# Loading a layer's first two weight groups later in the DMA queue of a hybrid attention kernel

## The chip, the cores and the metric

The kernel runs on one core of a Trainium2 chip. Its time is the device time of one execution in microseconds (us); the number that counts is the median of several runs. The core has five engines that run their own instruction streams and meet at semaphores: TensorE (PE in the profile; PEld is its weight load), VectorE (DVE), ScalarE (ACT), GpSimd (POOL) and SyncE (SP), which here issues every DMA.

## The reference, cut to what matters

The input is 4 sequences of 512 tokens with 128 channels. Four blocks are added to it one after the other, each on a layer-normed copy: a chunked linear attention, a stack of six layers, a retention block, and the same stack of six layers again. Nearly all of the time lies in the two stacks:

```python
for i in range(DEPTH):                                        # 6 layers
    x = attn_layer(shift_tokens(x), Wqkv[i], q_scale[i], k_scale[i], Wo[i]) + x
    x = ffn_layer(shift_tokens(x), ln_g[i], ln_b[i], W1[i], b1[i], W2[i], b2[i]) + x

def attn_layer(x, Wqkv, qs, ksc, Wo):                         # 16 heads of 64
    q, k, v = split(x @ Wqkv)
    q, k = rotary(l2norm(q) * qs), rotary(l2norm(k) * ksc)
    attn = softmax(8 * q @ k.T, masked to a window of 32 and the window before it)
    return (attn @ v) @ Wo
```

## The kernel before, in words

A stack is `stage_ffn`, called for phase 0 and phase 1. It works in steps: one step is one sequence of 512 tokens in one layer, so a phase has 6 x 4 = 24 steps and the kernel 48. In a step the 16 heads go in four groups ("quads", g = 0 to 3) of four heads. The steps overlap: while a step (`cur`) projects and scores its own quads, the tail of the step before (`prev`: its last scores, its last values, its output projection and its feed-forward part) is woven in between. Every engine has its order of work written out by hand in a function `step`; nothing is reordered by a scheduler.

What one quad goes through:

- `project(g)` on TensorE (lines 621 to 628): queries and keys of the quad from the weights `wh[:, g]` and `wl[:, g]` (the high and the low part of the split float32 weights). It first waits on the semaphore `w_qkv[g]`, which three DMAs raise: `wh`, `wl` and the small `pa` (the q and k gains). Values are projected for two quads at once by `project_v(i)`: pair 0 uses quads 0 and 1 and waits on `w_qkv[1]`, pair 1 waits on `w_qkv[3]`. Results go round in three PSUM banks, so that a projection waits until ScalarE has read the bank three before it.
- `evacuate(g)` on ScalarE (lines 800 to 810): squares to `u`, scaled values to `ab[:, g % 2]`. Before its first bank it waits until the DMAs that read the same half of `ab` two quads earlier have landed (`k_dma`, `q_dma` of g - 2).
- norms: GpSimd adds squares, TensorE sums them (`norms(g)`), ScalarE takes the inverse root, VectorE (`normalise_keys`, line 978, which raises `rope_k`) and GpSimd (`normalise_queries`, line 932, which raises `rope_q`) apply it with the rotary tables.
- `keys(g)` and `queries(g)` on SP (lines 508 to 526): 8 and 4 DMAs that lay the keys and queries out for the scores, `kb` and `qb`.
- `scores(g)` on TensorE (line 663), maximum, exponential, sums and a transpose on VectorE and ScalarE (`turn_weights`, line 1002, which raises `p_tr`), `weights(g)` on SP (8 DMAs to `tb`), and `values(g)` on TensorE (line 684).

TensorE's step begins with `mask_scores(-1)`, two short matmuls, and then `project(0)`, `values(-3)`, `project_out(0)`, `norms(0)`, the first half of `project(1)`, `project_out(1)` and `scores(-1)`, where a negative number counts quads of the step before (-1 is its quad 3).

A layer's weights stay in SBUF for its four steps. SP replaces them in the loop over layers (`at` = 1 to 5 in each phase, so 10 times in the kernel): the step called with `next_layer=at` is the last one of a layer and loads `wh`, `wl` and `pa` of the next layer, quad by quad (`load_qkv`); the step called with `new_layer=at`, the one after, loads the output and feed-forward weights (`load_out`, `load_ff`). The semaphore `v_ready` counts projected value tiles: 4 for each pair, 8 in a step. SP's queue is in order: what stands behind a wait or behind an issue on SP goes after it.

Of the kernel before, what the change touches and what calls it, by code (L numbers as in the profile page):

```python
# [3 lines left out]
def build_hybrid(nc, x_in, tabs, wa, wb, wf, out):  # L4
# [18 lines left out]
    TILES = N // 128  # L23
# [7 lines left out]
    with ctx:  # L31
# [344 lines left out]
        v_ready, v_read = Signal("v_ready", 1, 2 * TILES), Signal("v_read", 1, 2 * TILES)  # L376
# [21 lines left out]
        w_out, w_ff = Signal("w_out", 16), Signal("w_ff", 64)  # L398
        GRANTED = [xs_done, x_hi, x_lo, n_ready, rope_q, rope_k, k_dma, q_dma, s_ready, s_sub, p_tr, t_dma, *o_ready, *o_read, x2, val_done]

        SP_USES = [(1, -1), (1, 0), (1, 1), (1, 3), *((4, c) for c in range(-2, 2)), (8, -4), (8, 0)]
        PE_USES = [(1, -1), (1, 0), (1, 2), (2, -2), (3, -5), (3, -4), (3, -3), (3, 0), *((4, c) for c in range(-4, 1)),
                    *((8, c) for c in (-12, -8, -7, -6, -5, -4, -3, -2, -1, 0)), *((16, c) for c in range(-15, 1)),
                    *((256, c) for c in range(-128, 65, 64)), *((512, c) for c in range(-640, 129, 128))]
# [7 lines left out]
        def stage_ffn(phase):  # L412
            scope = ExitStack()
            with scope:
# [51 lines left out]
                def _(sp):  # L466
# [4 lines left out]
                    def rows_of_layer(at):  # L471

                        return [at * QUADS + g for g in range(QUADS)] + [at]

                    def load_qkv(at, quads):

                        for g in quads:
                            for part, to in enumerate((wh, wl)):
                                sp.dma_start(to[:, g].bitcast(F32), split_w[bass.ds(at[g], 1), part].rearrange("l c (q n) -> (l c) q n", q=6)).then_inc(w_qkv[g].sem, 16)
                            sp.dma_start(pa[:, g], wf["pa"][bass.ds(at[QUADS], 1)].rearrange("l c n -> (l c) n")).then_inc(w_qkv[g].sem, 16)  # L480

                    def load_out(at):
                        sp.dma_start(wout[:, :, :], wf["wout"][bass.ds(at, 1)].rearrange("l (k p) n -> p (l k) n", p=128)).then_inc(w_out.sem, 16)

                    def load_ff(at):
                        sp.dma_start(w1[:, :], wf["w1"][bass.ds(at, 1)].rearrange("l c n -> (l c) n")).then_inc(w_ff.sem, 16)
                        sp.dma_start(w2[:, 0:2, :], wf["w2"][bass.ds(at, 1), 0:256].rearrange("l (k p) n -> p (l k) n", p=128)).then_inc(w_ff.sem, 16)
                        sp.dma_start(w2[0:FFC[2], 2, :], wf["w2"][bass.ds(at, 1), 256:FF].rearrange("l p n -> (l p) n")).then_inc(w_ff.sem, 16)
                        sp.dma_start(pf[:, :], wf["pf"][bass.ds(at, 1)].rearrange("l c n -> (l c) n")).then_inc(w_ff.sem, 16)
# [12 lines left out]
                    def step(s, prev, cur, new_layer=None, next_layer=None):  # L502
                        now = Steps(sp, s + 1, SP_USES)

                        if next_layer is not None:
                            layer_rows = [sp.snap(r) for r in rows_of_layer(next_layer)]

                        def keys(g):

                            sp.wait_ge(s_ready.sem, now.count(s_ready, g - 1))  # L510
                            sp.wait_ge(rope_k.sem, now.count(rope_k, g))
                            for h in range(HQ):
                                rows = slice(32 * h, 32 * h + 32)
                                for a in range(2):
                                    to = 64 * a + 32 * (h % 2)
                                    sp.dma_start(kb[to:to + 32, h // 2, h % 2, PAD:], ab[rows, g % 2, 2 + a, :]).then_inc(k_dma.sem, 16)

                        def queries(g):

                            sp.wait_ge(rope_q.sem, now.count(rope_q, g))  # L520
                            for pair in range(2):
                                if pair and g == 0:

                                    sp.wait_ge(x2.sem, now.count(x2, -3))
                                for a in range(2):
                                    sp.dma_start(qb[64 * a:64 * a + 64, pair, :], ab[64 * pair:64 * pair + 64, g % 2, a, :]).then_inc(q_dma.sem, 16)

                        def weights(g):

                            sp.wait_ge(o_ready[1].sem, now.count(o_ready[1], g - 1))  # L530
                            sp.wait_ge(p_tr.sem, now.count(p_tr, g))
                            for r in range(4):
                                rows = slice(32 * r, 32 * r + 32)
                                sp.dma_start(tb[rows, r], ptb[rows, 1]).then_inc(t_dma.sem, 16)

                                if r:
                                    sp.dma_start(tb[32 * r - 32:32 * r, r], ptb[rows, 0]).then_inc(t_dma.sem, 16)
                                else:
                                    sp.dma_start(tb[96:128, 4, 0:12], ptb[rows, 0, 4:16]).then_inc(t_dma.sem, 16)

                        col = N if not prev else sp.snap((s + 1) % B * N)

                        def next_tokens():

                            sp.wait_ge(x_lo.sem, now.count(x_lo, -1))
                            sp.dma_start(xs[0:64, :], zT[0:64, bass.ds(col, N)]).then_inc(xs_done.sem, 16)
                            sp.dma_start(xs[64:128, 1:N], zT[64:128, bass.ds(col, N - 1)]).then_inc(xs_done.sem, 16)

                        if cur:
                            keys(0)  # L550
                            queries(0)
                            next_tokens()
                        if prev:
                            weights(-1)
                        if cur:
                            keys(1)
                            queries(1)
                            weights(0)
                            if next_layer is not None:


                                sp.wait_ge(v_ready.sem, now.count(v_ready, TILES - 1))
                                load_qkv(layer_rows, range(1))
                            keys(2)
                            queries(2)
                            if next_layer is not None:
                                load_qkv(layer_rows, range(1, 2))
                            if new_layer is not None:
                                sp.wait_ge(wo_ready.sem, now.count(wo_ready, -1))
                                load_out(new_layer)  # L570
                            weights(1)
                            keys(3)
                            queries(3)
                            weights(2)
                            if next_layer is not None:

                                sp.wait_ge(v_ready.sem, now.count(v_ready, 2 * TILES - 1))
                                load_qkv(layer_rows, range(2, QUADS))
                            if new_layer is not None:
                                sp.wait_ge(x2.sem, now.count(x2, -1))  # L580
                                load_ff(new_layer)

                    def later_sequences(first, end):
                        with sp.Fori(1, end) as b:
                            step(first + b, True, True)

                    sp.wait_ge(zeroed, 2)
                    step(FIRST, False, True)
                    with sp.Fori(1, DEPTH) as at:
                        later_sequences(FIRST - B + at * B, B - 1)  # L590
                        step(FIRST - 1 + at * B, True, True, next_layer=at)
                        step(FIRST + at * B, True, True, new_layer=at)
# [742 lines left out]
```

## Time and profile before

| | us |
|---|---|
| median of 3 runs (lowest, highest) | 3502.45 (3499.11, 3505.93) |
| profiled execution, its own time | 3499.11 |
| its span in the profile | 3497.3 |

| engine | busy, us | share of the span |
|---|---|---|
| PE | 3165.8 | 91% |
| DVE | 2895.0 | 83% |
| ACT | 2273.7 | 65% |
| PEld | 1997.4 | 57% |
| POOL | 1808.8 | 52% |

The profile shows one execution. Busy time counts instructions that compute; SP has none, its issues are seen in the timeline. The 40 slices of the page show PE at 9 tenths or more in nearly all slices of the two stacks, the first from about 200 to 1760 us and the second from about 1900 to 3450 us. The page's granted clock of TensorE (PEclk, 1.00 is 2.4 GHz and 0.50 is 1.2 GHz) is 0.9 to 1.0 in them. Shares over the whole span say little about one place in the program, so the rows further down are taken from single steps. A step is named by the start of its `project(0)` on TensorE.

### The profile page before, as it was taken

How to read it: one execution, taken by the hardware profiler on the slowest of the kernel's cores; microseconds unless marked ns; L12 is line 12 of the kernel's file. 1: busy time of each engine (PE TensorE's matmuls, PEld its weight loads, DVE VectorE, ACT ScalarE, POOL GpSimd, SP SyncE). 2: the span in 40 equal slices, each digit the busy share in tenths (PEclk: the TensorE clock that was granted, in tenths of full speed). 3: DMA queues.
4: the chain of work that ended last, by engine and by line, in shares of the span. 5: the costliest groups of instructions: out<-in, count | busy, mean ns of one | idle time of the engine just before them, and what ended most of it. 6: DMA issues, size and time to landing. Idle time of an engine off the chain costs nothing. (4 is left out here: it accounts for less than half of the span.)

```text
span 3497.3 us, 71552 instructions
## 1 busy us (share of the span) xinstructions
PE 3165.8 (91%) x25368; PEld 1997.4 (57%) x25560; DVE 2895.0 (83%) x2723; ACT 2273.7 (65%) x3693; POOL 1808.8 (52%) x823
## 2 busy tenths in 40 slices
PE   5769999999999999999956899999999999999996
PEld 3536655655656666666533566666666566566563
DVE  4559988988988988988924899898898898898994
ACT  1147776766766776777712677677777777777773
POOL 5535555555555555555500555555565555555551
PEclk8789999999999999999977999999999999999998
DMA  5444454454454554554411445445445445445442
GB/s 183 160 116 101 111 135 107 116 127 109 115 130 107 122 124 104 122 127 108 99 34 66 101 104 140 114 97 144 109 103 141 110 105 140 105 111 137 111 111 60
DMA packets 273778, 399.12 MB, mean 114 GB/s; under 512 B 75836, under 2 KB 104248, under 8 KB 273720
## 3 DMA queue, kind: packets, MB, share of 16 engines
q1 hardware_dynamic: 273720, 398.48, 46.4%
q8 instruction: 20, 0.33, 0.0%
q14 instruction: 38, 0.31, 0.0%
HBM read 66.34 MB, written 19.92 MB: 25 GB/s over the span
## 5 line engine op out<-in xcount | busy, mean ns | idle before, releaser
L927 POOL TENSOR_TENSOR f_w<-f_w,f_ab 128x1024 f32<-128x1024 f32 x192 | 554.9, 2890 | 568.2 <-DVE f_w L964 568.2
L923 POOL TENSOR_TENSOR f_u<-f_u 128x512 f32<-128x512 f32 x384 | 582.0, 1530 | 464.0 <-ACT f_u L809 464.0
L932 POOL TENSOR_TENSOR f_ab<-f_w,f_rn 128x1024 f32<-128x1024 f32 x192 | 588.3, 3064 | 321.8 <-DVE f_rn L974 310.7
L809 ACT ACTIVATE f_u<-ps 128x512 f32<-128x512 f32 x768 | 466.6, 608 | 162.9 <-PE ps L628 84.9
L810 ACT ACTIVATE f_ab<-ps,f_pa 128x512 f32<-128x512 f32 x768 | 540.8, 704 | 1.2
L964 DVE TENSOR_TENSOR f_w<-f_ab,f_tan 128x1024 f32<-128x1024 f32 x384 | 498.9, 1340 | 4.6 <-POOL f_ab L932 4.6
L626 PE MATMUL ps<-f_xh,f_wh 128*128 128x512 f32 x768 | 384.2, 500 | 118.3 <-ACT f_ab L810 100.6
L684 PE MATMUL ps<-f_tb,f_v 128*64 128x160 f32 (+1 forms) x6144 | 446.9, 299 | 18.4 <-DMA f_tb<-f_pt 17.1
L684 PEld LDWEIGHTS ps<-f_tb,f_v 128*64 128x64 f32 x6144 | 400.2, 139 | 107.7 <-issue 105.0
L663 PEld LDWEIGHTS ps<-f_kb,f_qb 128*32 128x32 f32 x12288 | 351.2, 117 | 161.4 <-issue 128.3
L821 ACT ACTIVATE ps<-ps 128x512 f32<-128x512 f32 x384 | 204.6, 574 | 359.2 <-PE ps L645 359.2
L663 PE MATMUL ps<-f_kb,f_qb 128*32 128x128 f32 x12288 | 409.5, 290 | 24.5 <-DMA f_qb<-f_ab 24.5
L645 PE MATMUL ps<-f_u,f_ones 128*128 128x512 f32 x768 | 371.0, 605 | 9.1 <-DVE f_ones L1074 6.5
L699 PE MATMUL ps<-f_ot,f_wout 128*128 128x512 f32 x768 | 366.5, 600 | 1.7 <-DVE zT L1062 1.7
L984 DVE TENSOR_REDUCE f_mx<-ps 128x16 f32<-128x1024 f32 x192 | 233.3, 1215 | 140.1 <-PE ps L663 139.2
L827 ACT ACTIVATE f_p<-f_p 128x1024 f32<-128x1024 f32 x192 | 203.2, 1058 | 198.6 <-DVE f_p L987 198.6
L993 DVE TENSOR_REDUCE f_rs<-f_p 128x16 f32<-128x1024 f32 x192 | 233.4, 1216 | 116.5 <-ACT f_p L827 116.5
L978 DVE TENSOR_TENSOR f_ab<-f_w,f_rn 128x1024 f32<-128x1024 f32 x192 | 310.6, 1618 | 6.6
L628 PE MATMUL ps<-f_xh,f_wl 128*128 128x512 f32 x768 | 308.8, 402 | 0.0
L627 PE MATMUL ps<-f_xl,f_wh 128*128 128x512 f32 x768 | 307.7, 401 | 0.0
L999 DVE TENSOR_TENSOR f_p<-f_p,f_rs 128x1024 f32<-128x1024 f32 x192 | 280.6, 1462 | 1.8
L626 PEld LDWEIGHTS ps<-f_xh,f_wh 128*128 128x128 f32 x768 | 147.6, 192 | 233.4 <-ACT f_ab L810 138.4
(169 smaller groups left out, 5034.2 us busy)
## 6 DMA issues: line engine op xcount, KB each, us to landing
f_kb<-f_ab SPq DMA_DIRECT2D x1536, 64.0 KB, 2.0
f_qb<-f_ab SPq DMA_DIRECT2D x768, 128.0 KB, 2.4
f_tb<-f_pt SPq DMA_DIRECT2D x1344, 64.0 KB, 2.0
f_wh<-split_w SPq DMA_DIRECT2D x48, 384.0 KB, 3.3
f_wl<-split_w SPq DMA_DIRECT2D x48, 384.0 KB, 3.5
a_w_raw<-wqkv SPq DMA_DIRECT2D x24, 384.0 KB, 4.0
split_w<-a_w_hi SPq DMA_DIRECT2D x24, 384.0 KB, 2.3
split_w<-a_w_lo SPq DMA_DIRECT2D x24, 384.0 KB, 2.8
```

Of the source, the lines that this page charges most:

```text
L626: nc.tensor.matmul(bank("qk", g, i), wh[:, g, i, :], xh[:, :], start=True, stop=False)
L645: last = nc.tensor.matmul(ps[:, NO[i], :], ones[:, :], u[:, 2 * i + 1, :], start=True, stop=True)
L663: last = nc.tensor.matmul(ps[rows, SS[tile // 2], c0:c0 + 128], qb[:, pair, w0:w0 + WIN], kb[:, pair, :, w0:w0 + 2 * WIN], start=False, st ...
L684: last = nc.tensor.matmul(ps[rows, NO[pair], 128 * tile:128 * tile + WIN * windows], v[:, tile, d0:d0 + 64], tb[:, 0:windows, tile * HQ + ...
L699: last = nc.tensor.matmul(f, wout[:, 2 * g + i, :], ot[:, 2 * g + i, :], start=g + i == 0, stop=g + i == QUADS)
L809: nc.scalar.activation(u[:, i, :], bank("qk", g, i), ACT.Square).then_inc(sq_done.sem, 1)
L810: nc.scalar.activation(ab[:, g % 2, i, :], bank("qk", g, i), ACT.Identity, scale=pa[:, g, i:i + 1]).then_inc(qk_read.sem, 1)
L923: nc.gpsimd.tensor_tensor(u[:, 2 * i + 1, :], u[:, 2 * i, :], u[:, 2 * i + 1, :], ALU.add).then_inc(sq_sum[i].sem, 1)
L927: nc.gpsimd.tensor_tensor(w[:, 0:2, :], w[:, 0:2, :], ab[:, k % 2, 0:2, :], ALU.add).then_inc(q_sum.sem, 1)
L932: nc.gpsimd.tensor_tensor(ab[:, k % 2, 0:2, :], w[:, 0:2, :], rn[:, 0:1, :].broadcast_to([128, 2, N]), ALU.mult).then_inc(rope_q.sem, 1)
L964: nc.vector.tensor_tensor(w[:, a:4:2, :], ab[:, k % 2, 1 - a:4:2, :], tan2[:, a:a + 1, :].broadcast_to([128, 2, N]), ALU.mult).then_inc(tu ...
L978: nc.vector.tensor_tensor(ab[:, k % 2, 2:4, :], w[:, 2:4, :], rn[:, 1:2, :].broadcast_to([128, 2, N]), ALU.mult).then_inc(rope_k.sem, 1)
```

## The change

Only SP's order in the last step of a layer changes, and one wait in it. Before, the weights of quad 0 were loaded after `weights(0)`, behind a wait for the step's first four value tiles, and those of quad 1 after `queries(2)`. Now both are loaded together after `keys(3)` and ahead of `queries(3)`, behind a wait for all eight value tiles. The weights of quads 2 and 3 stay behind `weights(2)`. The wait that they had moves up with the block, to the same count. The list `SP_USES` loses the entry of the count that is no longer waited for.

```diff
-        SP_USES = [(1, -1), (1, 0), (1, 1), (1, 3), *((4, c) for c in range(-2, 2)), (8, -4), (8, 0)]
+        SP_USES = [(1, -1), (1, 0), (1, 1), (1, 3), *((4, c) for c in range(-2, 2)), (8, 0)]
...
                             weights(0)
-                            if next_layer is not None:
-
-
-                                sp.wait_ge(v_ready.sem, now.count(v_ready, TILES - 1))
-                                load_qkv(layer_rows, range(1))
                             keys(2)
                             queries(2)
-                            if next_layer is not None:
-                                load_qkv(layer_rows, range(1, 2))
                             if new_layer is not None:
                                 sp.wait_ge(wo_ready.sem, now.count(wo_ready, -1))
                                 load_out(new_layer)
                             weights(1)
                             keys(3)
+                            if next_layer is not None:
+
+
+                                sp.wait_ge(v_ready.sem, now.count(v_ready, 2 * TILES - 1))
+                                load_qkv(layer_rows, range(2))
                             queries(3)
                             weights(2)
                             if next_layer is not None:
 
-                                sp.wait_ge(v_ready.sem, now.count(v_ready, 2 * TILES - 1))
                                 load_qkv(layer_rows, range(2, QUADS))
```

SP in the last step of a layer, before the change, from `keys(2)` back to what stands ahead of it and on to the DMA after it (`f_kb` is filled by `keys`, `f_qb` by `queries`, `f_tb` by `weights`; ISA and REGISTER_ALU rows compute addresses and counts):

```order
L562 ISA
L479 ISA
L479 DMA f_wh<-split_w 128x768
L479 ISA
L479 DMA f_wl<-split_w 128x768
L480 ISA
L480 DMA f_pa<-pa 128x4
L516 DMA f_kb<-f_ab 32x512 x8
L526 DMA f_qb<-f_ab 64x512 x4
L479 ISA
L479 DMA f_wh<-split_w 128x768
```

These were the weights of quad 0 ahead of `keys(2)` and the first of quad 1 behind `queries(2)`; none of these weight rows stands here any more.

SP at the end of the same step, before the change, from `keys(3)` to the first of `weights(2)`:

```order
L510 REGISTER_ALU
L516 DMA f_kb<-f_ab 32x512 x8
L526 DMA f_qb<-f_ab 64x512 x4
L534 DMA f_tb<-f_pt 32x512
L539 DMA f_tb<-f_pt 32x384
```

And the same place after the change:

```order
L516 DMA f_kb<-f_ab 32x512 x8
L569 REGISTER_ALU
L479 ISA
L479 DMA f_wh<-split_w 128x768
L479 ISA
L479 DMA f_wl<-split_w 128x768
L480 ISA
L480 DMA f_pa<-pa 128x4
L479 ISA
L479 DMA f_wh<-split_w 128x768
L479 ISA
L479 DMA f_wl<-split_w 128x768
```

The six weight DMAs of quads 0 and 1 now stand between `keys(3)` and `queries(3)` (the sixth, `f_pa` of quad 1, and then `f_qb`, follow the last row). SP has 647 rows before and after. The other engines run the same instructions in the same order.

## Rows read from the trace of the kernel before

**Rows 1.** Page, first part: busy time, share of the span and instructions.

```profile
PE 3165.8 (91%) x25368; PEld 1997.4 (57%) x25560; DVE 2895.0 (83%) x2723; ACT 2273.7 (65%) x3693; POOL 1808.8 (52%) x823
```

**Rows 2.** Windows by step: from:to, us, busy (count) of each engine, PEclk, DMA.

```profile
393.20:454.80 61.60, 60.08 (x515) 38.15 (x519) 57.71 (x54) 46.14 (x76) 35.81 (x16) 1.00 0.54 131
588.70:650.30 61.60, 60.06 (x515) 38.13 (x519) 57.79 (x54) 46.18 (x76) 35.83 (x16) 1.00 0.46 105
...
454.80:520.40 65.60, 61.53 (x516) 39.27 (x519) 56.48 (x54) 46.28 (x76) 35.71 (x16) 0.97 0.53 131
711.90:778.80 66.90, 62.76 (x516) 40.16 (x519) 56.48 (x54) 46.30 (x76) 35.72 (x16) 0.95 0.52 129
...
sum 660.80, PE 619.12 PEld 395.66 DVE 564.66 ACT 462.78 POOL 357.09; mean PE 61.91 PEld 39.57 DVE 56.47 ACT 46.28 POOL 35.71
...
520.40:588.70 68.30, 61.95 (x516) 39.66 (x519) 56.49 (x54) 46.31 (x76) 35.70 (x16) 0.95 0.44 103
```

**Rows 3.** Timeline of SP's issues about a layer's end: start, us, what.

```profile
434.91 0.59 SPq L537 DMA_DIRECT2D f_tb<-f_pt  x1
435.79 0.36 SPq L479 DMA_DIRECT2D f_wh<-split_w  x1
...
436.87 0.33 SPq L480 DMA_DIRECT2D f_pa<-pa  x1
...
456.88 4.94 SPq L516 DMA_DIRECT2D f_kb<-f_ab  x8
461.86 2.51 SPq L526 DMA_DIRECT2D f_qb<-f_ab  x4
...
469.66 0.42 SPq L479 DMA_DIRECT2D f_wh<-split_w  x1
...
472.21 0.38 SPq L480 DMA_DIRECT2D f_pa<-pa  x1
472.78 2.41 SPq L516 DMA_DIRECT2D f_kb<-f_ab  x4
```

**Rows 4.** Timeline of PE in the step from 454.8: start, us, what, [idle before].

```profile
454.80 0.50 PE L626 MATMUL ps<-f_xh,f_wh 128*128 128x512 f32 x1
...
466.89 1.95 PE L663 MATMUL ps<-f_kb,f_qb 128*32 128x128 f32 x64
...
483.37 0.50 PE L626 MATMUL ps<-f_xh,f_wh 128*128 128x512 f32 x1 [3.35 <-ACT f_ab L810]
```

**Rows 5.** Timeline of DVE (first row) and of ACT, the same step.

```profile
467.29 2.00 DVE L978 TENSOR_TENSOR f_ab<-f_w,f_rn 128x1024 f32<-128x1024 f32 x1
...
482.14 0.60 ACT L809 ACTIVATE f_u<-ps 128x512 f32<-128x512 f32 x1 [2.48 <-DMA f_qb<-f_ab]
```

**Rows 6.** DMA view, `f_pa` issued at 436.87, 727.81, 472.21: us to landing last.

```profile
f_pa<-pa SPq DMA_DIRECT2D x1, 2.0 KB, 3.3
...
f_pa<-pa SPq DMA_DIRECT2D x1, 2.0 KB, 3.9
...
f_pa<-pa SPq DMA_DIRECT2D x1, 2.0 KB, 6.4
```

**Rows 7.** Windows right after a PE idle gap; columns as in rows 2.

```profile
208.00:210.80 2.80, 2.80 (x7) 2.22 (x8) 0.00 (x0) 1.08 (x2) 0.00 (x0) 0.50 0.97 371
...
551.20:555.60 4.40, 4.37 (x59) 3.43 (x63) 0.00 (x0) 3.17 (x6) 3.01 (x3) 0.51 0.43 100
...
740.50:746.70 6.20, 6.20 (x70) 4.66 (x71) 0.91 (x1) 3.15 (x6) 4.83 (x3) 0.50 0.30 71
```

**Rows 8.** Timeline of SP at the loop's end, phase 0, then phase 1.

```profile
536.94 0.36 SPq L489 DMA_DIRECT2D f_pf<-pf  x1
540.65 4.32 SPq L516 DMA_DIRECT2D f_kb<-f_ab  x7
...
2242.68 0.35 SPq L489 DMA_DIRECT2D f_pf<-pf  x1
2243.90 1.15 SPq L516 DMA_DIRECT2D f_kb<-f_ab  x2
```

## The prediction

> **What bounds the kernel now.** I read the page's first part, then windows cut at each start of `project(0)`, then the timelines of SP and PE about one change of layer. PE leads on the page [rows 1]. The windows say how close it is to the limit: a step that has no loads, and one that carries only the two early weight loads, take the same 61.60 us, and PE is busy for 60.06 to 60.08 of them at the full clock [rows 2]. The reader is to see two things there. PE has about 1.5 us of idle time in a step, so a pause of PE goes into the time almost one for one. And the two loads that the change moves cost nothing where they stand.
>
> The steps that are longer are those just after a change of layer: 65.60 and 66.90 us, and 660.80 us for all ten of this kind [rows 2]. The cause is SP's queue. The keys of the new step's quad 0 are ready when `normalise_keys` ends at 467.29 + 2.00 = 469.29 [rows 5], but SP is then still at `weights(2)` and the six weight DMAs of quads 2 and 3, and issues them at 472.78 [rows 3], 3.5 us late. `queries(0)` follows late, ScalarE waits for its landing [rows 5], holds the bank, and PE stands for 3.35 us [rows 4]. The step after that pays in the same way for `load_ff`, 68.30 us [rows 2]; it isn't touched.
>
> **What is removed.** The early loads: 393.20 to 454.80 with them is as long as 588.70 to 650.30 without. Taking them away from the middle of the step gives 0. The removed wait is behind values that were long projected; it gives 0 as well.
>
> **What is added: a wait at the head of the next layer.** `project(0)` of the new layer waits on `w_qkv[0]`. PE reaches it at 454.80 [rows 4]. The loads that raise that semaphore are now queued behind `keys(3)`, which SP begins at 456.88, since it needs the quad's keys, and ends when `queries(3)` starts, at 461.86 [rows 3]. So PE is at the wait 7 us before SP can issue the load. The step's end on PE doesn't depend on it, so the stop is in full:
> - first weight issue, 461.86 plus 0.3 for the register work that lies ahead of it (434.91 + 0.59 to 435.79 in the old place): 462.1.
> - `pa`, the last of the three, 1.08 us behind it (435.79 to 436.87) [rows 3]: 463.2.
> - its landing: 3.3 us at best and 3.9 in other places where one quad's set is first in line; 6.4 where a set stands behind another quad's [rows 6]. Quad 0's set is first here, so I take 3.6: 466.8.
> - stop of PE: 466.8 - 454.8 = 12.0 us. Bounds 11.7 and 14.8.
>
> The value wait that now stands ahead of the block costs 0: all eight tiles are projected before `scores(2)`, and `keys(3)` already waits for these scores.
>
> **Clock after the stop.** Granted clock in the rows right behind PE's pauses is 0.50 to 0.51 (1.2 GHz) for 2.8, 4.4 and 6.2 us [rows 7]. What that costs is what a late step has beyond its pause: 4.0 - 3.35 = 0.65 and, with the longer stretch, 5.3 - 3.35 = about 1.95 [rows 2, 4]. I take the middle, 1.3; bounds 0.65 and 3.1 (half of 6.2).
>
> The Trainium skill ("TensorE: Matmul & The Clock Gate", section on HAM oscillation) prices a stretch at the low clock at half its length. On the 4.4 us stretch that would be 2.2 instead of 1.3 and the sum 97 instead of 88; that the low clock follows a pause, this trace shows.
>
> **What is given back.** In the new step everything starts 12 us later, SP doesn't. The block is six issues, 2.9 us long (469.66 to 472.59) [rows 3]. It pushes `queries(3)`, `weights(2)` and the loads of quads 2 and 3 back by about 3.1 us, so SP is through at 472.6 + 3.1 = 475.7. The new step's quad 0 keys are ready at 469.3 + 12.0 + 1.3 = 482.6. SP waits for them for 7 us instead of being 3.5 late, and the whole excess of this kind of step goes: 660.8 - 10 x 61.6 = 44.8 us, 4.5 for each. The cover of the moved issues is the same stop: `scores(-1)`, the first reader of `queries(3)`, moves from 466.89 [rows 4] to about 479, while the last of `queries(3)` is issued by 467.6 (2.5 us from 465.1); `weights(2)` and the weights of quads 2 and 3 are read later still. Without the stop these 3.1 us would come on top of the 3.5. VectorE and GpSimd also run their backlog down during the stop, which can be worth a little of PE's 1.5 us of idle time; I count 0 and keep 1.0 in the bounds.
>
> **Sum.** 12.0 + 1.3 - 4.5 = 8.8 us for each change of layer. There are ten (five in each phase; the first layer's load is not moved): 88 us. The profiled execution took 3499.1 with a span of 3497.3, so it would be 3587. It was the lowest of three runs, 3.3 below the median, and against the median of 3502.5 the forecast is 3590. With each term at its bound: 11.7 + 0.65 - 4.5 - 1.0 = 6.9, and 12.6 (landing at 4.2) + 3.1 - 4.5 = 11.2, so 3571 to 3614.
>
> The Trainium skill ("DMA: Bandwidth & Descriptors", section on the anatomy of one DMA, a fit for descriptors that GpSimd writes) gives 2.0 us plus the bytes at 436 GB/s. For a set of 768 KB that is an estimate of 3.8 us from the first issue, where the rows here make it 1.1 + 3.6 = 4.7; by the page the sum would be 79.
>
> **The rivals.**
> 1. *The weights of quad 1 slow quad 0's down.* Six transfers stand close together behind eight key DMAs. If the first set lands as the second one does at 472.21, 6.4 us [rows 6], the stop is 14.8, the sum (14.8 + 1.3 - 4.5) x 10 = 116 and the time 3618. Against it: 727.81 is the first of such a pair and lands in 3.9.
> 2. *Nothing is given back.* If the keys of quad 0 were late for another reason than SP's queue, the new step would keep its 4.5: 133 us, 3635. Against it stands SP's last issue right ahead of 472.78 [rows 3].
> 3. *The other side: the queue gets lighter and that decides.* The six issues leave the middle of the step and the late keys come in time, 4.5 us for each layer, so 3502 - 45 = 3457. This decides from the point where stop and clock together cost less than 4.5 us, which wants the weights landed by 458, before `keys(3)` has even been issued. Only an order in the program other than the one read here would do that.
> 4. *No change*, stop and relief equal: the same condition, with 4.5 for 13.3.
> 5. *Code loading on SP.* After the loop's last issue SP goes back to its top. In phase 0 the next issue comes 3.35 us after the last one's end (537.30 to 540.65), in phase 1 0.87 us (2243.03 to 2243.90) [rows 8], with the same instructions. The change shifts code only inside the loop and keeps the row count, so I expect no difference; if one phase changed its kind, that is 4 x 2.5 = 10 us to either side. It sits in the range.
>
> **How the numbers follow.** The forecast has 0.83, rival 1 0.08, rival 2 0.05, rivals 3 and 4 0.02 each. The range leaves out the far ones and holds the bounds of the sum, with a few us for rival 5 at the low end: 3568 to 3616. Faster by over 0.2% (about what a measurement of this kernel tells from no change) 0.02, within 0.2% 0.02, slower 0.96.
>
> **What would show it.** Ten windows from the last `project(0)` of a layer to the next should be about 73.6 us instead of 61.6, each with one PE pause of 12 us ahead of `project(0)` put down to a DMA of `f_pa` or `f_wl`; before, no such pause stands inside a phase. The steps that follow should fall from 66.1 on average to about 62.9 and lose the 3.35 us pause at line 626, and SP's `keys(0)` there should wait for VectorE. The steps after those should stay at 65 to 69. Landing of quad 0's `pa` should read 3.3 to 4.2. It is wrong if the pause is much shorter than 11 us (then the weights came earlier than SP's queue lets them), if the following step keeps its pause, or if the time comes out below 3560.

## The result: 96 us slower, and the profile after

| | before | after |
|---|---|---|
| median, us | 3502.86 | 3598.92 |
| lowest to highest (4 runs each) | 3499.11 to 3505.93 | 3585.8 to 3599.8 |
| profiled execution, own time | 3499.11 | 3594.74 |
| its span | 3497.3 | 3593.0 |

The ratio is 1.0267, with a 95% interval from 1.0249 to 1.0284. Forecast were 3590 us and a range from 3568 to 3616.

The page of the kernel after. First the busy times, which answer to [rows 1]:

```profile
PE 3163.0 (88%) x25368; PEld 1992.0 (55%) x25560; DVE 2902.4 (81%) x2723; ACT 2277.0 (63%) x3693; POOL 1805.2 (50%) x823
...
PEclk8779999999999999999977999999999999999998
```

The engines run the same number of instructions as before and their busy times differ by 7.4 us at most; PE's is 3 us lower. The 96 us are waiting, and the list of PE's waits (us in total, times, longest) says for what:

```profile
PE ps L623 <- DMA f_pa<-pa: 137.8, 12, 14.2
PE ps L623 <- ACT f_ab L807: 77.0, 51, 6.1
```

Line 623 is line 626 of before (the file is three lines shorter). Twelve waits for the small gain table `pa`, the last of quad 0's three DMAs: ten at the layers' heads, 120.4 us in all, and one at the start of each phase, which was there before. In the second row stands what is left of the waits for a bank; it was 100.6 us before. So PE has gained ten waits and lost part of another kind, as the prediction had it.

Windows of the last and of the first step of a layer, cut at each start of `project(0)`; the columns are those of [rows 2], shown are the first two of the ten and the sum of the ten:

```profile
397.80:473.90 76.10, 60.44 (x516) 38.16 (x519) 64.29 (x60) 46.96 (x76) 39.13 (x17) 0.92 0.48 116
668.40:741.80 73.40, 60.31 (x515) 38.09 (x518) 64.17 (x60) 46.85 (x76) 39.17 (x17) 0.95 0.46 110
...
sum 739.20, PE 603.73 PEld 381.19 DVE 642.21 ACT 469.00 POOL 391.61; mean PE 60.37 PEld 38.12 DVE 64.22 ACT 46.90 POOL 39.16
...
473.90:537.60 63.70, 62.17 (x514) 39.79 (x518) 50.33 (x47) 45.91 (x75) 31.68 (x15) 0.96 0.49 123
741.80:804.80 63.00, 61.47 (x515) 39.39 (x519) 50.36 (x47) 45.65 (x75) 31.67 (x15) 0.97 0.54 137
...
sum 633.80, PE 618.47 PEld 395.93 DVE 503.58 ACT 457.72 POOL 316.85; mean PE 61.85 PEld 39.59 DVE 50.36 ACT 45.77 POOL 31.68
```

The account of the 95.7 us by which the span grew: the ten last steps of a layer went from 616.0 to 739.2 (+123.2), the ten first steps from 660.8 to 633.9 (-26.9, [rows 2] against the last row above), all the rest together by -0.6. PE's busy time in the last steps is 60.4 on average, 0.3 above a plain step; in the first steps it is 61.8, because part of it runs at the low clock.

One head of a layer in the timelines, SP first and PE second (start, us, what, idle before):

```profile
461.52 4.94 SPq L516 DMA_DIRECT2D f_kb<-f_ab  x8
466.73 0.36 SPq L479 DMA_DIRECT2D f_wh<-split_w  x1
...
467.81 0.33 SPq L480 DMA_DIRECT2D f_pa<-pa  x1
...
481.48 0.54 SPq L534 DMA_DIRECT2D f_tb<-f_pt  x1
...
488.27 0.33 SPq L479 DMA_DIRECT2D f_wh<-split_w  x1
...
490.11 4.95 SPq L516 DMA_DIRECT2D f_kb<-f_ab  x8
...
473.86 0.79 PE L623 MATMUL ps<-f_xh,f_wh 128*128 128x512 f32 x1 [14.15 <-DMA f_pa<-pa]
...
479.15 2.29 PE L681 MATMUL ps<-f_tb,f_v 128*64 128x160 f32 x32
```

`keys(3)` ends at 466.46, the weights follow at 466.73 and PE starts at 473.86, when `pa` has landed. This is the longest of the ten stops (11.4 to 14.15, mean 12.0). The row at 481.48 is `weights(2)`: it starts not behind `queries(3)`, at about 472.4, but only when the values at 479.15 are done. More on that below.

### The profile page after: what moved, and what is told of

It reads as the page before. It is cut to its first block and busy times, and to the rows that moved or that the text cites. A ratio compares the mean times of both kernels' runs of the same rounds, so it can differ in the third digit from the quotient of the medians.

```text
span 3593.0 us, 71552 instructions
## 1 busy us (share of the span) xinstructions
PE 3163.0 (88%) x25368; PEld 1992.0 (55%) x25560; DVE 2902.4 (81%) x2723; ACT 2277.0 (63%) x3693; POOL 1805.2 (50%) x823
## 5 line engine op out<-in xcount | busy, mean ns | idle before, releaser
L660 PEld LDWEIGHTS ps<-f_kb,f_qb 128*32 128x32 f32 x12288 | 339.6, 114 | 155.0 <-issue 123.7
L660 PE MATMUL ps<-f_kb,f_qb 128*32 128x128 f32 x12288 | 395.3, 283 | 23.9 <-DMA f_qb<-f_ab 23.9
```

The lines of the kernel that those rows point to most:

```text
L660: last = nc.tensor.matmul(ps[rows, SS[tile // 2], c0:c0 + 128], qb[:, pair, w0:w0 + WIN], kb[:, pair, :, w0:w0 + 2 * WIN], start=False, st ...
```

## The experiments

The table holds what the traces of all kernels show for the ten changes of layer. "Last" and "first" are the sums over the ten last and the ten first steps of a layer (a plain step is 61.6, ten are 616), "stop" is PE's mean idle time ahead of `project(0)`, "low clock" the mean time at 1.2 GHz within the first step. All in us.

| kernel | median | last | first | stop | low clock |
|---|---|---|---|---|---|
| before | 3502.9 | 616.0 | 660.8 | none | 4.8, behind the pause inside |
| after | 3598.9 | 739.2 | 633.9 | 12.0 | 4.2 |
| quad 0 early | 3515.8 | 616.1 | 670.0 | none | 3.4, behind the pause inside |
| quad 1 early | 3598.5 | 741.7 | 637.5 | 12.3 | 5.1 |
| ahead of keys(3) | 3505.7 | 652.6 | 631.9 | 3.4 | 3.9 |
| behind queries(3) | 3619.6 | 763.7 | 631.7 | 14.5 | 3.8 |
| all weights in the stop | 3594.6 | 737.5 | 632.4 | 11.9 | 3.9 |
| filler in the stop | 3589.2 | 736.3 | 618.0 | filled | 0.3 |
| its control | 3612.4 | 738.4 | 636.1 | 11.8 | 4.7 |
| before, quads 2 and 3 early | 3459.1 | 616.1 | 616.2 | none | 0 |
| and ff later | 3442.8 | 615.9 | 615.9 | none | 0 |
| and SP without loops | 3406.2 | 616.1 | 616.2 | none | 0 |

### Which of the two loads: quad 0 back, or quad 1 back

Quad 0's load returns to its old place, quad 1's stays behind `keys(3)`:

```diff
                             weights(0)
+                            if next_layer is not None:
+                                sp.wait_ge(v_ready.sem, now.count(v_ready, TILES - 1))
+                                load_qkv(layer_rows, range(1))
...
                             keys(3)
                             if next_layer is not None:
                                 sp.wait_ge(v_ready.sem, now.count(v_ready, 2 * TILES - 1))
-                                load_qkv(layer_rows, range(2))
+                                load_qkv(layer_rows, range(1, 2))
```

> Quad 0's weights go back to their old place in the middle of the step, quad 1's stay between keys(3) and queries(3). Theory (the stop is project(0) waiting for quad 0's load, queued behind keys(3)): the stop at the head of the new layer is gone. project(1) in turn waits for quad 1, landed about 3.5 us after PE reaches it, but that pause lies inside the time that the late keys(0) cost anyway; keys(0) comes 1.5 us later than in the kernel before, since three issues are still in its way. So about 67 us for the first step of a layer and 61.6 for the last, about 15 us above the kernel before: 3518 us (3508 to 3535). Rival (loads at the end of the step cost by their number, or through queries(3) behind them, whichever quad they are): about half of the loss, 3550 us.

Measured: 3515.76 us, ratio to before 1.0029 (1.0017 to 1.0042). The stop at the head is gone. PE now stops inside the first step, at `project(1)`; this is the row of PE's timeline:

```profile
472.25 0.79 PE L627 MATMUL ps<-f_xh,f_wh 128*128 128x512 f32 x1 [3.13 <-DMA f_pa<-pa]
```

The first steps sum to 670.0, 9 us more than before, though each has a pause of about 3 us at this place. The pause for a bank later in the step, 3.4 us and more before, has shrunk to between 0.8 and 2.1. That confirms that a pause there lies inside the time that the late `keys(0)` costs anyway.

The other half, quad 1 back at its old place and quad 0 behind `keys(3)`:

```diff
                             queries(2)
+                            if next_layer is not None:
+                                sp.wait_ge(v_ready.sem, now.count(v_ready, TILES - 1))
+                                load_qkv(layer_rows, range(1, 2))
...
                             keys(3)
                             if next_layer is not None:
                                 sp.wait_ge(v_ready.sem, now.count(v_ready, 2 * TILES - 1))
-                                load_qkv(layer_rows, range(2))
+                                load_qkv(layer_rows, range(1))
```

> The other half: quad 1's weights at their old place, quad 0's between keys(3) and queries(3). Theory: the stop of PE stays at about 12 us for each layer, since the first DMA of quad 0 is issued at the same time as in the changed kernel, and the late keys are still made up for: 3590 to 3600 us, within 10 us of the changed kernel. Rival (six transfers close together slow quad 0's landing, as at the first change of layer, 7.0 us): the landing is never above 4.2 us and the time is 5 to 15 us below the changed kernel. Rival (number of issues): 3550 us.

Measured: 3598.54 us, ratio 1.0272 (1.0255 to 1.029), the same as the whole change. The stop is 12.3 on average, from 11.6 to 13.0. Quad 0's load alone makes the loss. Taking the three neighbouring DMAs away did not shorten its landing: `pa` took 3.5 to 4.9 us, 4.2 on average, against 3.2 to 5.9 and 3.8 in the changed kernel. So rival 1 (the two sets slow each other down) falls as well.

### The place in the queue as a dose

The block ahead of `keys(3)`, and in another kernel behind `queries(3)`:

```diff
+                            if next_layer is not None:
+                                sp.wait_ge(v_ready.sem, now.count(v_ready, 2 * TILES - 1))
+                                load_qkv(layer_rows, range(2))
                             keys(3)
-                            if next_layer is not None:
-                                sp.wait_ge(v_ready.sem, now.count(v_ready, 2 * TILES - 1))
-                                load_qkv(layer_rows, range(2))
                             queries(3)
```

> The block of quads 0 and 1 stands ahead of keys(3) instead of behind it, in a gap in which SP is idle (453.4 to 456.9 us in the profile of the kernel before). Theory: the issue comes 8.4 us earlier, so PE's stop falls from 12 to about 3.6 us; with 1 to 2 us for the low clock and the 4.5 us of late keys given back, stop and relief nearly balance: 3508 us (3495 to 3525). Rival (nothing is given back, the new step keeps its 4.5 us whatever happens at its head): 3550 us. Rival (the place does not matter, only that both sets go together): 3599 us.

Measured: 3505.74 us, ratio 1.0005 (0.9995 to 1.0014), no difference from the kernel before. It is not nothing that happens there. In its waits list the same wait is still present, shorter:

```profile
PE ps L621 <- ACT f_ab L805: 78.1, 52, 6.1
PE ps L621 <- DMA f_pa<-pa: 51.5, 12, 9.2
```

The last steps are 36.6 us longer than ten plain ones and the first steps 28.9 us shorter than before. Two effects of opposite sign nearly cancel. This is the prediction's fourth rival, at another place in the queue.

```diff
                             keys(3)
-                            if next_layer is not None:
-                                sp.wait_ge(v_ready.sem, now.count(v_ready, 2 * TILES - 1))
-                                load_qkv(layer_rows, range(2))
                             queries(3)
+                            if next_layer is not None:
+                                sp.wait_ge(v_ready.sem, now.count(v_ready, 2 * TILES - 1))
+                                load_qkv(layer_rows, range(2))
```

> The block stands one place later, behind queries(3). Theory (the stop is as long as SP's queue ahead of the load): four issues of 2.5 us more lie ahead of it, the stop grows from 12 to 14.6 us, the rest of the step stays, 25 us more than the changed kernel: 3624 us (3615 to 3632). Rival (the stop ends with something else than this load): no change against 3599 us.

Measured: 3619.64 us, ratio 1.0325 (1.0308 to 1.0343). The stop grew from 12.0 to 14.5 us, by the 2.5 us that SP takes to issue `queries(3)`.

```profile
PE ps L621 <- DMA f_pa<-pa: 162.3, 12, 16.0
```

Stops of 3.4, 12.0 and 14.5 us for three places in SP's queue, while the first steps stay at 631.7 to 633.9: the length of the stop is set by what stands ahead of quad 0's load on SP, and the relief is had as soon as PE stops at all.

### What the relief is

The relief was to be that `keys(0)` no longer comes late. This kernel takes the lateness away from the kernel before by another way and has no stop:

```diff
                             weights(1)
+                            if next_layer is not None:
+                                sp.wait_ge(v_ready.sem, now.count(v_ready, 2 * TILES - 1))
+                                load_qkv(layer_rows, range(2, QUADS))
                             keys(3)
                             queries(3)
                             weights(2)
-                            if next_layer is not None:
-
-                                sp.wait_ge(v_ready.sem, now.count(v_ready, 2 * TILES - 1))
-                                load_qkv(layer_rows, range(2, QUADS))
```

> The kernel before, with quads 0 and 1 at their old places and the six weight DMAs of quads 2 and 3 moved from behind weights(2) to ahead of keys(3), into the 3.4 us in which SP is idle there. This takes away only the late keys(0). Theory: the first step of a layer falls from 66.1 to 61.6-61.8 us and loses its PE pause, ten times 4.5 us: 3459 us (3452 to 3472). Rival (the excess of these steps comes from elsewhere, for instance from the traffic of the loads): no more than 10 us gained, 3495 us.

Measured: 3459.13 us, ratio 0.9874 (0.9857 to 0.989). The window of a layer's first step is now that of a plain step, PE's busy time included; [rows 2] had 65.60 and 66.90 for it:

```profile
456.80:518.40 61.60, 60.08 (x515) 38.10 (x519) 57.77 (x54) 46.20 (x76) 35.81 (x16) 1.00 0.56 139
709.50:771.10 61.60, 60.08 (x516) 38.12 (x519) 57.75 (x54) 46.22 (x76) 35.81 (x16) 1.00 0.56 139
```

And SP's timeline about it:

```profile
455.60 0.41 SPq L479 DMA_DIRECT2D f_wh<-split_w  x1
...
458.15 0.38 SPq L480 DMA_DIRECT2D f_pa<-pa  x1
458.87 4.95 SPq L516 DMA_DIRECT2D f_kb<-f_ab  x8
...
471.64 3.67 SPq L516 DMA_DIRECT2D f_kb<-f_ab  x6
```

The six issues fill the gap ahead of `keys(3)`, which still starts 2.07 us after `project(0)`, as before, and `keys(0)` comes 14.9 us after it where it came at 18.0 ([rows 3], 472.78 against 454.80). All 45 us of the ten first steps were SP's queue. The price that the prediction gave to the relief is right.

### What is left of the first step's excess

After the change the first steps are still 17.9 us above ten plain ones, where 13 was forecast. `weights(2)` was seen to wait in the timeline above, so SP's queue could be the reason. All twelve weight DMAs were put into the stop:

```diff
                             queries(3)
-                            weights(2)
                             if next_layer is not None:
-
                                 load_qkv(layer_rows, range(2, QUADS))
+                            weights(2)
```

> The changed kernel with quads 2 and 3 ahead of weights(2) instead of behind it, so that SP issues all twelve weight DMAs while PE stands. In the profile of the changed kernel weights(2) is held until values(-3) is done (its buffer tb), so keys(0) of the new step is issued only 0.4 us after it is ready. Theory A (the 1.8 us that the new step has over 61.6 are PE's low clock): 3590 to 3602 us, the stop and the new step stay as they are. Theory B (they are SP's queue): the new step is 61.6 to 62 us, 3581 us.

Measured: 3594.58 us (3587.25 to 3600.37), ratio 1.0255 (1.0237 to 1.0273), which overlaps with that of the change. The first steps stay at 632.4. SP now stands idle ahead of `keys(0)`, and the excess is there all the same, so it isn't SP's queue.

That leaves the clock. In the next kernel PE runs 45 matmuls while it would wait. Their result is overwritten by `project(0)`; they do no part of the computation.

```diff
                             pe.wait_ge(x_lo.sem, now.count(x_lo, -1))
+                            if filler:
+                                bank_free("qk", 0, 0)
+                                for _ in range(filler):
+                                    nc.tensor.matmul(bank("qk", 0, 0), wh[:, 3, 0, :], xh[:, :], start=True, stop=True)
                             project(0, range(4))
...
-                    steps_of(pe, step)
+                    step(FIRST, False, True)
+                    with pe.Fori(FIRST + 1, FIRST + B) as s:
+                        step(s, True, True)
+                    with pe.Fori(FIRST // B + 1, FIRST // B + DEPTH) as at:
+                        step(at * B, True, True, filler=45)
+                        with pe.Fori(1, B) as b:
+                            step(at * B + b, True, True)
+                    step(FIRST + STEPS, True, False)
```

> The changed kernel with 45 extra matmuls (128x512, their result is overwritten) that PE runs at the head of a layer's first step ahead of the wait for the weights; a layer's first step gets code of its own in PE's program. They take 10.3 us at full clock, less than the shortest stop of 11.4, so only the clock should change. Theory A (low clock): granted clock stays 1.00 through the stop, the stop is as long as before counted with its matmuls, the new step falls from 63.4 to 61.6-62 us, 3599 - 18 = 3581 us (3574 to 3588). Theory B (SP's queue or other engines): 3599 us.

Measured: 3589.16 us, ratio 1.0241 (1.0224 to 1.0258). PE's timeline at a layer's head, and the windows of the stop, of the first 4.8 us behind it and of the whole step:

```profile
462.19 10.65 PE L732 MATMUL ps<-f_xh,f_wh 128*128 128x512 f32 x45
474.04 0.50 PE L623 MATMUL ps<-f_xh,f_wh 128*128 128x512 f32 x1 [1.20 <-DMA f_pa<-pa]
...
462.20:474.00 11.80, 10.64 (x46) 8.42 (x45) 6.60 (x7) 0.77 (x1) 3.39 (x1) 1.00 0.47 138
474.00:478.80 4.80, 4.76 (x36) 3.72 (x38) 0.00 (x0) 3.75 (x8) 1.28 (x1) 1.00 0.72 212
474.00:535.70 61.70, 60.05 (x514) 38.24 (x519) 50.43 (x47) 45.45 (x75) 31.66 (x15) 1.00 0.55 140
```

The stop is as long as before, but the granted clock stays at 1.00 and the first step takes 61.7 us. Over the ten it is 618.0 instead of 633.9. The one that doesn't fit, 63.0 us, had 2.4 us of idle time behind the filler and 3.4 us of low clock.

The gain is 10 us, not the 18 expected, since the twelve second steps of a layer became 13 us longer in all (804.4 against 791.2). PE's program has another layout in this kernel, and the filler might not be the cause. The control has the same program with `filler=0`.

> Control of the filler run: the same PE program, with its own code for a layer's first step, without the 45 extra matmuls. The filler run took 16 us off the new steps but its second steps were 13 us longer in all than the changed kernel's, because SP issued keys(0) there later. Theory A (that is the price of the other layout of code, and the filler is worth what the low clock costs): new steps at 63.4 us with the low clock, second steps long as with the filler, 3589 + 16 = 3605 us (3599 to 3612). Theory B (the filler makes the second steps longer): 3599 us, as the changed kernel.

Measured: 3612.37 us, ratio 1.0321 (1.0298 to 1.0343); the first steps are back at 636.1 with 4.7 us of low clock each, and the second steps are long here too, 806.6. So the layout costs about 13 us and the filler is worth 23 us between the medians (3612.4 - 3589.2), 18 of them in the first steps of the profiled executions (whose spans differ by 17 in all). Why another layout of PE's code makes SP issue `keys(0)` later in the second steps (up to 21.9 us after `project(0)` where it was 20.7 at most) wasn't looked into.

### A version that beats both

The kernel with quads 2 and 3 early has one excess left, that of the second steps. There `load_ff` stands ahead of `keys(0)`. It was moved one step on, behind `weights(-1)`:

```diff
+                        if ff_layer is not None:
+                            sp.wait_ge(x2.sem, now.count(x2, -2))
+                            load_ff(ff_layer)
...
-                            if new_layer is not None:
-                                sp.wait_ge(x2.sem, now.count(x2, -1))
-                                load_ff(new_layer)
...
                     with sp.Fori(1, DEPTH) as at:
+                        step(FIRST - B + 1 + at * B, True, True, ff_layer=at - 1)
                         later_sequences(FIRST - B + at * B, B - 1)
```

> As the run before, and the feed-forward weights are loaded one step later, behind weights(-1) of a layer's second step, instead of ahead of keys(0) of it (the first layer's too; for this a layer's second step gets code of its own in SP's program). Theory: the second step's excess, 49.8 us over the ten in the profile of the kernel before, goes as far as load_ff and not the loop's jump back causes it: 3459 - 50 + 12 = 3421 us (3405 to 3445). Rival (more code on SP costs as much in loading as the order saves): 3450 us or more.

Measured: 3442.78 us, ratio 0.9828 (0.9812 to 0.9844), better but 22 us short of the forecast. The windows of a first and of a second step, and SP's last issues of the first step and the next one:

```profile
465.10:526.70 61.60, 60.09 (x516) 38.14 (x519) 57.77 (x54) 46.18 (x76) 35.83 (x16) 1.00 0.56 140
526.70:592.00 65.30, 61.49 (x516) 39.23 (x519) 56.44 (x54) 46.26 (x76) 35.73 (x16) 0.97 0.46 108
...
540.32 0.59 SPq L533 DMA_DIRECT2D f_tb<-f_pt  x1
540.95 0.59 SPq L536 DMA_DIRECT2D f_tb<-f_pt  x1
544.36 3.68 SPq L515 DMA_DIRECT2D f_kb<-f_ab  x6
```

No load is in the way any more, and still 2.8 us pass from the end of one issue, 541.54, to the next at 544.36. Between them lies the loop's jump back. The trace puts the time right behind the branch instruction, which ends at 541.72 while SP's next instruction starts at 544.17. At all eight such jumps this gap is 2.4 to 2.65 us. In this kernel it is so in both phases, where the kernel before had it in the first alone ([rows 8]): its gaps behind the branch are 2.55 to 2.8 us in phase 0 and 0.3 in phase 1. The steps at which the loop ends without a jump are at 61.6. So the jump was taken away, by writing SP's 25 steps of a phase one after another. The addresses that the loop computed in registers are constants then, and the first layer's feed-forward weights are loaded at the start again.

```diff
-                    with sp.Fori(1, DEPTH) as at:
...
+                    for n in range(STEPS + 1):
+                        layer, b = divmod(n, B)
+                        inner = 0 < layer < DEPTH
+                        step(FIRST + n, n > 0, n < STEPS, new_layer=layer if b == 0 and inner else None,
+                             next_layer=layer + 1 if b == B - 1 and layer < DEPTH - 1 else None, ff_layer=layer if b == 1 and inner else None)
```

> The order of the run with the later feed-forward load, with SP's steps written out one after another instead of in loops (the first layer's feed-forward weights are loaded at the start again). In the run with loops, keys(0) of every second step was 2.8 us late right behind the loop's jump back, with no load left in its way. Theory (the jump is the cause): all steps of a layer but the first two of a phase at 61.6 us, 3411 us (3403 to 3425). Rival (so much straight code costs SP as much in loading): 3440 us or more.

Measured: 3406.16 us (3403.01 to 3409.24), ratio 0.9731 (0.9712 to 0.975): 96 us faster than the kernel before, and 193 faster than the changed one, with the same work on every computing engine. A first and a second step of a layer:

```profile
460.06:521.70 61.64, 60.12 (x515) 38.13 (x519) 57.86 (x54) 46.27 (x76) 35.84 (x16) 1.00 0.56 139
521.70:583.38 61.68, 59.94 (x515) 38.21 (x519) 57.74 (x54) 46.22 (x76) 35.83 (x16) 1.00 0.49 114
```

## Why the prediction was right, and where it wasn't

**The stop.** Right in place, cause and size: 12.0 us forecast, 12.0 of idle time measured, with another 0.3 in the length of the last steps (123.2 in all against 120): before, `project(0)` started while the last mask matmul was still running (454.69 + 0.38 against 454.80), now that matmul ends ahead of the stop. The first weight issue came 0.27 us behind `keys(3)` (0.3 taken). The landing of `pa` was 3.8 on average (3.6 taken), but its spread was given too small: two of ten lay above the 3.3 to 4.2 named, with 4.4 and 5.9, and two a tenth below it.

**The low clock: the term that was mis-sized.** 1.3 us were taken, 1.8 measured (17.9 over ten). The 1.3 was the middle of what a late step has beyond its whole pause of 3.35 us: 0.65 us for the shorter stretch, 1.95 for the longer [rows 2, 4]. The step that failed is this subtraction. A plain step pauses at the same matmul too, by the trace of the kernel before:

```profile
419.17 0.50 PE L626 MATMUL ps<-f_xh,f_wh 128*128 128x512 f32 x1 [0.77 <-ACT f_ab L810]
```

So the pause added 3.35 - 0.77 = 2.6 us, and 1.4 of the 4.0 are left for the clock. PE's busy time says the same: 61.53 against 60.08 in a plain step [rows 2], 1.45 us for a stretch of 3.4, and 62.76 against 60.08, 2.7 us for one of 6.8. That is 0.42 and 0.39 for each us at the low clock. Behind the stop at the head it is 0.41 to 0.43 in the mean of every kernel of the table that has one. In the changed kernel the shortest stretches, 2.9 us, cost 1.2 and the longest, 5.6 to 5.7, cost 2.4. So a stretch costs about the same in both places, though different matmuls run in it. The window of the first stretch shows PE busy throughout at half the clock, 12 matmuls in 5.0 us:

```profile
473.86:478.86 5.00, 5.00 (x12) 3.81 (x12) 0.00 (x0) 3.11 (x6) 1.28 (x1) 0.50 0.24 59
```

That the clock is the cause is shown by the filler and its control. The Trainium skill ("TensorE: Matmul & The Clock Gate", section on HAM oscillation) takes half of the stretch, an estimate of 2.1 us for the mean of 4.2. The measured 1.8 lies a little below that, and nearer to it than to the 1.3 taken.

**What is given back.** The amount was right: 4.5 us for each layer go, as the kernel with quads 2 and 3 early shows by itself. One step of its reasoning failed, however. The prediction had SP go on with `weights(2)` and the last loads at once and then wait 7 us for the keys. It left out the wait in line 530: `weights(2)` needs the values of quad 1 to be read from `tb`, and `values(-3)` stands behind `project(0)` on PE, so it was held by the same stop. In the profile SP is idle from 472.4 to 481.48 instead. It is through with its last load at 489.59, and the keys are ready at 489.74. The cover was 0.15 us thick where 7 was claimed. `keys(0)` goes out at 490.11, 0.4 us after it is ready, which is also what it takes where SP stands idle ahead of it (all weights in the stop). The cover held, and making it thicker gained nothing that could be told from no change (3594.6 against 3598.9 us, both with a scatter of over 12 us).

**The sum.** 12.3 + 1.8 - 4.5 = 9.6 us for each layer and 96 us in all, against 8.8 and 88. The idle time that VectorE's and GpSimd's shorter backlog might have saved was counted as 0 and is 0: with the filler the new step's keys are ready 13.7 us after `project(0)` instead of 14.5, and the step still takes 61.6 us, as PE is full.

**The rivals.** The neighbouring loads (rival 1) did not lengthen the stop: without them it was 12.3 against 12.0. One landing of 5.9 us in ten was seen with them and none above 4.9 without, which is too few to put down to them. Rival 2 fell with the first step's 63.4 us, rivals 3 and 4 with the stop itself. Code loading on SP (rival 5) changed next to nothing between before and after: `keys(0)` of the second steps behind a jump comes 20.2 to 20.7 us after `project(0)` in phase 0 and 17.7 in phase 1, where it was 20.0 to 20.3 and 17.7; that it was real at the jump the last two runs make likely. What these two showed is that the jump costs, and their traces that the time lies behind the branch itself; that it is code loading was not measured.

**What it would have shown.** The last steps at 73.9 (73.6 named), the first at 63.4 (62.9 named), the second steps unchanged, all as said.

## What to carry to other kernels

When a load is moved in an in-order issue queue, find out what the instruction ahead of it in the queue waits for, and compare that moment with the one at which the load is first needed: here the load was put behind a wait that ends 2 us after its consumer is due, and issue and landing came on top. A stop isn't only loss, since whatever was late for another reason catches up in it; price both before giving a sum, and look up each wait that the queue meets on its way, also those held by the stopped engine itself. An engine that computes nothing can be the one that bounds: with PE busy for 60.1 of 61.6 us in a plain step, the order of SP's issues and its loop were worth 96 us in either direction.

## What the runs showed of the hardware that was not expected

- After a stop of 11 to 16 us TensorE ran at 1.2 GHz for 2.9 to 6.0 us of its next work, and each us of it cost 0.41 to 0.43 us of the step in the mean of each kernel, close to the 0.39 and 0.42 that it cost in the middle of a step. Extra matmuls in the stop held the clock at 2.4 GHz, worth 18 us over ten first steps.
- SP's jump back to the top of its loop took 2.8 us from one issue to the next in both phases of one kernel, and in the kernel before 3.35 us in one phase and 0.87 in the other. The difference lay between the branch and the next instruction, 2.4 to 2.8 us at twelve jumps and 0.3 at the four others. With straight code of 25 steps the time fell by 37 us.
- Another layout of PE's program alone, with the same work, made the kernel 13 us slower.
